# Spreading the expert gates over partitions with TensorE instead of a round trip through DRAM

## The chip, the cores and the metric

The kernel runs on one core of one Trainium2 chip. The metric is the device time of one execution, in microseconds (us). The core has five engines that run side by side: PE (TensorE, matrix products; its weight loads are listed apart as PEld), DVE (VectorE), ACT (ScalarE), POOL (GpSimd) and SP (SyncE, which here only issues DMAs). They wait for each other with semaphores. PE writes only to PSUM, eight banks of 512 float32 in each of 128 partitions; DVE and ACT read PSUM and SBUF.

## The reference

The input `x` has 4 x 2048 tokens of width 256. After a layer norm, two branches see the same normalised tokens `xn`, and the output is `x + attention(xn) + ffn(xn)`. Attention has 16 heads and a softmax over a dot product and a "helical" term. The change is in the other branch:

```python
shared = silu(X @ sW1 + sb1) @ sW2 + sb2
logits = einsum('btd,ed->bte', X, routing_W) + expert_bias
activation = sqrt(softplus(logits))
top_vals, top_idx = top_k(activation, 2)            # of 8 experts
combine = sum(one_hot(top_idx, 8) * top_vals[..., None], axis=-2)
hdn = silu(einsum('nd,edh->enh', Xf, rW1) + rb1[:, None, :])
y = einsum('enh,ehd->end', hdn, rW2) + rb2[:, None, :]
routed = einsum('ne,end->nd', cf, y)
```

So each token has eight gates, of which two are not zero, and expert e's hidden values of a token are weighed with the token's gate e. Hidden width is 128, and there is a shared expert with no gate: nine hidden blocks a token.

## The kernel before

The kernel has four stages, one after the other. `split_weights` loads the weights and splits each into a rounded high part and a low part. `tokens` goes over 16 tiles of 512 tokens: layer norm, the projections to q, k and v, the router, the experts, and a partial output to DRAM. `attention` goes over 64 heads. `project` adds everything up. `tokens` is unrolled for the first and the last four tiles, and a hardware loop of two turns does the eight between.

All matrix products of `tokens` are made from high and low parts: `exact` (L366 to L371) issues six matmuls for one result. Within a tile PE runs this order (`batch`, L399): q/k projection 0 and 1 (`project_qk`, twelve matmuls of 512 columns); the v and router projection of four sub-tiles of 128 tokens (24 matmuls of 264 columns) into `ps_v`, a pair of PSUM banks used in turn; q/k projection 2 and 3; the second layer of the tile before (`second_layer`, four sub-tiles; in each 27 matmuls of 256 columns and one with only 30 rows, L395, for the biases), with the turning of the gates (`turn_gate`) after its third sub-tile; and then the nine hidden blocks, e = 0 to 8, six matmuls of 512 columns each (L435), with the transposes of the next tile (`transpose_x`) after block 4. The hidden blocks take turns in `ps_a`, another pair of banks, so block e waits for ACT to have read block e - 2.

ACT reads each hidden block with silu (L306) and rounds the weighed block to its high part (`round_hid`, L313). Its order is written by hand: silu 0, round 0, silu 1 to 4, the rounding of the next tile's `xt`, then silu e and round e - 4 for e = 5 to 8, then round 5 to 8, a table load, and the next tile's q/k roundings (L289). DVE multiplies the hidden blocks with the gates (`weigh_hid`, L509), makes the low parts (`low_hid`, L513), and has the router.

The gates are computed with tokens on partitions (`gate`, three copies of eight gates and two ones, so 30 columns). The multiplication needs gate e of 512 tokens on all 128 partitions. Before, this went so: PE turns `gate` into 30 rows of 512 tokens (L377, `ps_v` bank 0); ACT copies eight of them to `gate_t` (L300); SP stores them to DRAM (`GS`, L217), waits for the store, and loads them back broadcast to 128 partitions into `gate_b` (L220, two DMAs of 1 MB); DVE waits for the load in L507. Beside it DVE makes `gate_s` (L500, L502), 30 rows which hold the high part of the gates, their low part, and the high part again: their sum over the first two is the whole gate. L395 used it already for the biases.

Semaphores count up over the kernel: `gate_t_ready` (turned), `gate_t_out` (copied), `gate_out` (stored), `gate_in` (loaded), `gate_s_ready` (split), `gated` (a hidden block weighed).

Of the kernel before, what the change touches and what calls it, by code (L numbers as in the profile page):

```python
# [7 lines left out]
F32 = mybir.dt.float32  # L8
# [10 lines left out]
P = 128  # L19
# [29 lines left out]
def split_weights(nc, a):  # L49

    with ExitStack() as ctx:
# [7 lines left out]
        w2_raw = sb("w2_raw", [P, NX, E], F32)  # L59
        b2_raw = sb("b2_raw", [B2_ROWS, E], F32)  # L60
        b2_rounded = sb("b2_rounded", [B2_ROWS, E], F32R)
        w_in, hel_in, small_in = sem("w_in"), sem("hel_in"), sem("small_in")
        hi_done, hel_rounded_done, hel_done, lo_done, hel_out = (
            sem("hi_done"), sem("hel_rounded_done"), sem("hel_done"), sem("lo_done"), sem("hel_out"))
        with nc.Block() as block:

            @block.sync
            def _(sp):
                sp.dma_start(hel_raw[:, :], a["hel_w"]).then_inc(hel_in, 16)
                sp.dma_start(low_row[:, :], a["low_row"]).then_inc(hel_in, 16)  # L70
                sp.dma_start(raw[:, :, :], a["wcat"].rearrange("(c p) n -> p c n", p=P)).then_inc(w_in, 16)
                sp.dma_start(a["ident_sb"][:, :], a["ident"]).then_inc(small_in, 16)
                sp.dma_start(w2_raw[:, :, :], a["w2"]).then_inc(small_in, 16)
                sp.dma_start(b2_raw[:, :], a["b2"]).then_inc(small_in, 16)
                sp.dma_start(a["low_gate"][:, :], a["low_b2"]).then_inc(small_in, 16)
                sp.dma_start(a["bqk_sb"][:, :], a["bqk"]).then_inc(small_in, 16)
                sp.dma_start(a["b1_sb"][:, :], a["b1"]).then_inc(small_in, 16)
                sp.dma_start(a["bvr_sb"][:, :], a["bvr"].partition_broadcast(P)).then_inc(small_in, 16)
                sp.dma_start(a["earlier_sb"][:, :], a["earlier"].partition_broadcast(P)).then_inc(small_in, 16)
                sp.wait_ge(small_in, 8 * 16)  # L80
                sp.wait_ge(hel_done, 1)
                for b in range(B):
                    sp.dma_start(a["WS"][b * H:(b + 1) * H].rearrange("h k n -> k h n"),
                                 hel_split[:, :].bitcast(F32).rearrange("k (h n) -> k h n", h=H)).then_inc(hel_out, 16)
                sp.wait_ge(hel_out, B * 16)

            @block.vector
            def _(dve):
# [13 lines left out]
                last.then_inc(lo_done, 1)  # L102
                dve.wait_ge(small_in, 8 * 16)
                dve.tensor_copy(a["w2_hi"][:, :, :], w2_raw[:, :, :])
                dve.tensor_copy(b2_rounded[:, :], b2_raw[:, :]).then_inc(hi_done, 1)
                dve.wait_ge(hi_done, 2)
# [6 lines left out]
def tokens(nc, a):  # L113

    with ExitStack() as ctx:
# [33 lines left out]
        gate = sb("gate", [P, SUB, 3, NE + 2])  # L149
        gate_t = sb("gate_t", [NE, TOK])  # L150
        gate_r = sb("gate_r", [GB, TOK], F32R)
        gate_s = sb("gate_s", [GB, 2, TOK], F32R)
        gate_b = sb("gate_b", [P, NE, TOK])
        hid = sb("hid", [P, RING, TOK])
# [14 lines left out]
            sem("hidden_ready"), sem("silu_done"), sem("gated"), sem("hid_hi_ready"), sem("hid_lo_ready"), sem("y_mm"), sem("y_ready"))  # L169
        router_step, exp_ready, log_ready, soft_ready, active_ready, gate_ready, gate_t_ready, gate_t_out = (  # L170
            sem("router_step"), sem("exp_ready"), sem("log_ready"), sem("soft_ready"), sem("active_ready"),
            sem("gate_ready"), sem("gate_t_ready"), sem("gate_t_out"))
        gate_r_ready, gate_s_ready = sem("gate_r_ready"), sem("gate_s_ready")
        ln_step, stats_ready, rank_ready = sem("ln_step"), sem("stats_ready"), sem("rank_ready")
        qk_out, pairs_hi_ready, pairs_lo_ready, pairs_out = (
            sem("qk_out"), sem("pairs_hi_ready"), sem("pairs_lo_ready"), sem("pairs_out"))
        gate_out, gate_in = sem("gate_out"), [sem("gate_in0"), sem("gate_in1")]
        v_out, y_out = [sem(f"v_out{j}") for j in range(2)], sem("y_out")
# [5 lines left out]
        with nc.Block() as block:  # L184

            @block.sync
            def _(sp):
# [11 lines left out]
                def batch(b, first, last):  # L199
                    for j in range(TILES):  # L200
# [4 lines left out]
                        for m in range(4):  # L205
# [6 lines left out]
                            if m == 1:  # L212
                                sp.wait_ge(vr_out, (t + 1) * SUB)
                                sp.dma_start(a["VS"][bass.ds(b * H, H), :, j * SUB * D:(j + 1) * SUB * D].rearrange("h p k -> p h k"),
                                             v[:, j % 2].rearrange("p h k d -> p h (k d)")).then_inc(v_out[j % 2], 16)
                        sp.wait_ge(gate_t_out, t + 1)
                        sp.dma_start(a["GS"], gate_t[:, :]).then_inc(gate_out, 16)  # L217
                        sp.wait_ge(gate_out, (t + 1) * 16)
                        for k in range(2):
                            sp.dma_start(gate_b[:, k * 4:(k + 1) * 4, :],  # L220
                                         a["GS"][k * 4:(k + 1) * 4, :].rearrange("(o e) t -> o e t", o=1).broadcast_to([P, 4, TOK])).then_inc(gate_in[k], 16)
                        for part, (tile, ready) in enumerate(((pairs_hi, pairs_hi_ready), (pairs_lo, pairs_lo_ready))):
# [53 lines left out]
            def _(act):  # L276
# [19 lines left out]

                def copy_gate_t(t):
                    act.wait_ge(gate_t_ready, t + 1)
                    wait(act, gate_out, t * 16)
                    act.activation(gate_t[:, :], ps_v[0:NE, 0, :], ACT.Copy).then_inc(gate_t_out, 1)  # L300

                def silu(t, j, e):
# [12 lines left out]
                def batch(b, first, last):  # L315
                    for j in range(TILES):
# [13 lines left out]
                        act.preload_act_table_set(SILU_SET)  # L330
                        if not (first and j == 0):
                            copy_gate_t(t)
                        silu(t, j, 0)
                        round_hid(t, j, 0)
                        for e in range(1, 5):
                            silu(t, j, e)
                        if first and j == 0:
                            copy_gate_t(t)
                        if not (last and j == TILES - 1):
# [13 lines left out]
            def _(pe):  # L353
# [19 lines left out]
                def turn_gate(t):  # L373
# [4 lines left out]
                    mm.then_inc(gate_t_ready, 1)  # L378

                def second_layer(t, j, s):  # L380

# [17 lines left out]
                def batch(b, first, last):  # L399
                    for j in range(TILES):  # L400
# [13 lines left out]
                        project_qk(1)  # L414
                        wait(pe, gate_t_out, t)
                        wait(pe, gate_s_ready, t)
                        for s in range(SUB):
                            wait(pe, vr_out, t * SUB + s - 1 if s >= 2 else t * SUB)
                            exact(ps_v[:, s % 2, 0:VR],
                                  [lambda c, f=f, s=s: f(c, s * P, P) for f in xt],  # L420
                                  [lambda c, w=w: w[:, c, VR_COL:VR_COL + VR] for w in (w_hi, w_lo)]).then_inc(vr_ready, 1)
# [3 lines left out]
                        if not start:  # L425
                            for s in range(SUB):
                                second_layer(t - 1, j - 1, s)
                                if s == 2:
                                    turn_gate(t)
                        for e in range(NX):  # L430
                            if e < 2:
                                pe.wait_ge(qk_lo_ready, t * 4 + 3 + e)
                            else:
                                pe.wait_ge(silu_done, t * NX + e - 1)
                            exact(ps_a[:, e % 2, :],  # L435
                                  [lambda c, w=w, e=e: w[:, c, W1_COL + e * FH:W1_COL + (e + 1) * FH] for w in (w_hi, w_lo)],
                                  [lambda c, f=f: f(c, 0, TOK) for f in xt]).then_inc(hidden_ready, 1)
                            if e == 4:
                                if start:
                                    turn_gate(t)  # L440
                                if not (last and j == TILES - 1):
                                    transpose_x(t + 1)

                batch(0, True, False)
# [7 lines left out]
            def _(dve):  # L452
# [45 lines left out]
                def split_gate(t, j):  # L498
                    dve.wait_ge(gate_t_out, t + 1)
                    dve.tensor_copy(gate_r[:, :], ps_v[0:GB, 0, :]).then_inc(gate_r_ready, 1)  # L500
# [4 lines left out]
                def weigh_hid(t, j, e):  # L505
                    dve.wait_ge(silu_done, t * NX + e + 1)
                    dve.wait_ge(gate_in[(e - 1) // 4], (t + 1) * 16)  # L507
                    slot = hid[:, (j * NX + e) % RING, :]
                    dve.tensor_tensor(slot, slot, gate_b[:, e - 1, :], ALU.mult).then_inc(gated, 1)  # L509

# [593 lines left out]
def project(nc, a):  # L1104
# [92 lines left out]
    "x": (N, E), "wcat": (E, WCOLS), "hel_w": (GROWS, H * 2 * P), "low_row": (GROWS, 1), "ident": (P, P),  # L1197
    "w2": (FH, NX, E), "b2": (B2_ROWS, E), "low_b2": (B2_ROWS, 2), "bqk": (P, 4), "b1": (FH, NX), "bvr": (VR,), "earlier": (NE * NE,), "woT": (E, E),
}
SCRATCH = {  # L1200
    "QS": (NH, 2, D, S), "KS": (NH, 2, D, S), "QE": (NH, 2, 2, D, HALF), "KE": (NH, 2, 2, D, HALF),
    "VS": (NH, P, TB * D), "WS": (NH, GROWS, 2 * P), "OS": (NH, P, 512), "RS": (NH, 4, 512),
    "PART": (N, E), "GS": (NE, TOK),
}


def build(nc):
# [6 lines left out]
    with ExitStack() as ctx:  # L1214
        for name, shape, dt in (("w_hi", [P, EC, WCOLS], F32R), ("w_lo", [P, EC, WCOLS], F32R), ("w2_hi", [FH, NX, E], F32R), ("w2_lo", [FH, NX, E], F32R),
                                ("b2_split", [B2_ROWS, E], F32R), ("low_gate", [B2_ROWS, 2], F32), ("bqk_sb", [P, 4], F32),
                                ("b1_sb", [P, NX], F32), ("bvr_sb", [P, VR], F32), ("earlier_sb", [P, NE * NE], F32)):
# [52 lines left out]
```

## Time and profile before

| | us |
|---|---|
| three runs | 4163.63, 4169.60, 4169.62 (median 4169.6) |
| the profiled execution | 4166.45 |
| its span (first to last record) | 4164.7 |
| `split_weights`, up to the first load of `tokens` | 0 to 44.4 |
| `tokens` | 44.4 to 740.4 |
| `attention` and `project` | 740.4 to 4164.7 |

Engine times are busy times in that one execution. In a timeline, a row gives the start, the duration, the engine, the line, the tile written and the tiles read, and in square brackets how long the engine had been idle before it and who released it. Matmuls overlap: the time that one costs in a stream is the distance from its start to the next one's start, not its duration. PEclk is the clock granted to TensorE, 1.00 for 2.4 GHz and 0.50 for 1.2 GHz. Buffer numbers are left out of names, so that `sb_w_hi` is the high part of either weight.

### The profile page before, as it was taken

How to read it: one execution, taken by the hardware profiler on the slowest of the kernel's cores; microseconds unless marked ns; L12 is line 12 of the kernel's file. 1: busy time of each engine (PE TensorE's matmuls, PEld its weight loads, DVE VectorE, ACT ScalarE, POOL GpSimd, SP SyncE). 2: the span in 40 equal slices, each digit the busy share in tenths (PEclk: the TensorE clock that was granted, in tenths of full speed). 3: DMA queues.
4: the chain of work that ended last, by engine and by line, in shares of the span. 5: the costliest groups of instructions: out<-in, count | busy, mean ns of one | idle time of the engine just before them, and what ended most of it. 6: DMA issues, size and time to landing. Idle time of an engine off the chain costs nothing. (4 is left out here: it accounts for less than half of the span.)

```text
span 4164.7 us, 62963 instructions
## 1 busy us (share of the span) xinstructions
PE 3865.6 (93%) x21986; PEld 2650.7 (64%) x21986; DVE 2582.2 (62%) x3443; ACT 2645.6 (64%) x2914; POOL 107.9 (3%) x59
## 2 busy tenths in 40 slices
PE   3999999499999999999999999999999999999955
PEld 2887888366666666666666666666666666666634
DVE  4666665566666666666666666666666666666512
ACT  2555555277677777677777777777777776776720
POOL 0111111000000000000000000000000000000000
PEclk9999999699999999999999999999999999999988
DMA  6565655355544544444455545544444455545336
GB/s 194 181 204 176 202 182 184 80 109 110 109 105 104 107 103 104 101 103 100 102 110 109 110 102 106 107 101 105 103 100 100 105 110 109 108 100 108 84 104 238
DMA packets 263184, 508.35 MB, mean 122 GB/s; under 512 B 68659, under 2 KB 157521, under 8 KB 252625
## 3 DMA queue, kind: packets, MB, share of 16 engines
q1 hardware_dynamic: 254642, 498.79, 50.0%
q10 hardware_dynamic: 8448, 8.39, 0.6%
q8 instruction: 50, 0.82, 0.1%
q14 instruction: 44, 0.35, 0.0%
HBM read 188.40 MB, written 116.26 MB: 73 GB/s over the span
## 5 line engine op out<-in xcount | busy, mean ns | idle before, releaser
L783 ACT ACTIVATE sb_probs<-ps_attention 128x1024 f32<-128x1024 f32 x2048 | 1970.0, 1027 | 931.8 <-PE ps_attention L828 879.2
L828 PE MATMUL ps_attention<-sb_qa,sb_ka 128*128 128x512 f32 x4096 | 1315.0, 402 | 4.3 <-DMA sb_qb<-sb_shift_lo 4.3
L828 PE MATMUL ps_attention<-sb_qb,sb_kb 114*128 114x512 f32 x4096 | 1289.0, 396 | 0.0
L828 PEld LDWEIGHTS ps_attention<-sb_qa,sb_ka 128*128 128x128 f32 x4096 | 756.0, 189 | 375.5 <-issue 217.7
L840 PE MATMUL ps_attention<-sb_probs,sb_v_ones 128*32 128x512 f32 x8192 | 942.5, 595 | 0.0
L828 PEld LDWEIGHTS ps_attention<-sb_qb,sb_kb 114*128 114x128 f32 x4096 | 775.8, 189 | 180.5
L840 PEld LDWEIGHTS ps_attention<-sb_probs,sb_v_ones 128*32 128x32 f32 x8192 | 289.9, 109 | 455.5 <-issue 327.0
L947 DVE COPY sb_q_own<-ps_attention 128x512 f32<-128x512 f32 x128 | 88.5, 691 | 405.4 <-PE ps_attention L852 405.4
L999 DVE TENSOR_REDUCE sb_row_max<-ps_attention 128x8 f32<-128x1024 f32 x128 | 156.4, 1222 | 77.9 <-PE ps_attention L869 77.9
L947 DVE COPY sb_k_mate<-ps_attention 128x512 f32<-128x512 f32 x128 | 88.6, 692 | 179.5 <-PE ps_attention L852 179.5
L947 DVE COPY sb_q_mate<-ps_attention 128x512 f32<-128x512 f32 x128 | 88.5, 691 | 178.5 <-PE ps_attention L852 178.5
L869 PE MATMUL ps_attention<-sb_kb,sb_qb 48*128 48x128 f32 x1024 | 143.7, 282 | 54.0 <-DVE sb_k_mate L947 47.9
L869 PEld LDWEIGHTS ps_attention<-sb_kb,sb_qb 48*128 48x128 f32 x1024 | 125.0, 189 | 105.4 <-DVE sb_k_mate L947 73.5
L370 PE MATMUL ps_tokens<-sb_xt_hi,sb_w_hi 128*128 128x512 f32 x416 | 172.4, 414 | 14.8 <-ACT sb_hid L306 8.1
L306 ACT ACTIVATE sb_hid<-ps_tokens,sb_b_sb 128x512 f32<-128x512 f32 x144 | 99.1, 688 | 123.2 <-PE ps_tokens L370 120.8
L947 DVE COPY sb_k_own<-ps_attention 128x512 f32<-128x512 f32 x128 | 88.5, 692 | 141.2 <-PE ps_attention L852 141.2
L370 PE MATMUL ps_tokens<-sb_xt_hi,sb_w_lo 128*128 128x512 f32 x416 | 167.9, 404 | 0.0
L370 PE MATMUL ps_tokens<-sb_xt_lo,sb_w_hi 128*128 128x512 f32 x416 | 167.8, 403 | 0.0
L388 PE MATMUL ps_tokens<-sb_w_hi,sb_hid_hi 128*128 128x256 f32 x576 | 167.1, 290 | 0.0
L392 PE MATMUL ps_tokens<-sb_w_hi,sb_hid_lo 128*128 128x256 f32 x576 | 162.4, 282 | 0.8 <-DVE sb_hid_lo L513 0.8
L389 PE MATMUL ps_tokens<-sb_w_lo,sb_hid_hi 128*128 128x256 f32 x576 | 161.9, 281 | 0.0
L1165 PE MATMUL ps_project<-sb_wo,sb_normed 128*128 128x256 f32 x256 | 78.3, 473 | 80.8 <-DVE sb_normed L1181 80.8
(130 smaller groups left out, 4126.8 us busy)
## 6 DMA issues: line engine op xcount, KB each, us to landing
sb_ka<-sb_k_high SPq DMA_DIRECT2D x256, 256.0 KB, 4.9
sb_gate_b<-GS SPq DMA_DIRECT2D x32, 1024.0 KB, 6.3
sb_qa<-sb_q_high SPq DMA_DIRECT2D x128, 256.0 KB, 3.5
sb_qa<-sb_q_low SPq DMA_DIRECT2D x128, 256.0 KB, 4.7
sb_qb<-sb_q_high SPq DMA_DIRECT2D x128, 256.0 KB, 5.6
sb_kb<-sb_k_low SPq DMA_DIRECT2D x128, 256.0 KB, 6.0
sb_q_src<-QE SPq DMA_DIRECT2D x128, 128.0 KB, 5.5
sb_k_src<-KE SPq DMA_DIRECT2D x128, 128.0 KB, 2.5
```

The source lines that it names most:

```text
L306: act.activation(hid[:, (j * NX + e) % RING, :], ps_a[:, e % 2, :], ACT.Silu, bias=a["b1_sb"][:, e:e + 1]).then_inc(silu_done, 1)
L370: mm = pe.matmul(out, lhs[l](c), rhs[r](c), start=(k == 0), stop=(k == len(terms) - 1))
L388: pe.matmul(out, hid_hi[:, e, s * P:(s + 1) * P], w2_hi[:, e, :], start=(e == 0), stop=False)
L389: pe.matmul(out, hid_hi[:, e, s * P:(s + 1) * P], w2_lo[:, e, :], start=False, stop=False)
L392: pe.matmul(out, hid_lo[:, e, s * P:(s + 1) * P], w2_hi[:, e, :], start=False, stop=False)
L783: act.activation(probs[:, tb % (2 * GROUP), half * HALF:(half + 1) * HALF], ps_s[:, BUF[k], :], ACT.Exp, scale=0.125).then_inc(exp_done, 1)
L828: mm = pe.matmul(ps_s[:, BUF[k], c * 512:(c + 1) * 512], rows[K][s][0:depth, tb * P:(tb + 1) * P], rows[Q][s][0:depth, at:at + 512], start ...
L840: mm = pe.matmul(ps_o[32 * c:32 * c + 32, :], v_ones[:, s, tb, :], probs[:, tb % (2 * GROUP), c * 512:(c + 1) * 512], start=(tb == 0), sto ...
L869: mm = pe.matmul(ps_s[:, SPARE_BUF, r * P:(r + 1) * P], q[:, blk * P:(blk + 1) * P], sample, start=True, stop=True)
L947: dve.tensor_copy(dst[:, chunk * 512:(chunk + 1) * 512], ps_h).then_inc(hel_out, 1)
L999: dve.tensor_reduce(row_max[:, 0, part * half:(part + 1) * half], ps_s[:, SPARE_BUF, :].rearrange("p (r t) -> p r t", r=half), AX.X, ALU.m ...
L1165: mm = pe.matmul(ps[:, t % 2, s // 2, (s % 2) * E:(s % 2 + 1) * E], normed[:, t % 2, c, s * P:(s + 1) * P], wo[:, c, :], start=(c == 0), s ...
```

## The change

The store, the wait and the broadcast load are gone, with ACT's copy and the tensors `gate_t`, `gate_b` and `GS`. Instead a constant matrix `select` of 30 x 8 x 128 is loaded once; its slice e has a one in rows e and 10 + e of every column, and zeros else. A matmul with that slice as weights and `gate_s` as the moving operand writes gate e, high and low part summed, to all 128 partitions of a `ps_v` bank, and DVE multiplies from there.

```diff
@@ split_weights
+                sp.dma_start(select_raw[:, :, :], a["sel"]).then_inc(small_in, 16)
...
-                sp.wait_ge(small_in, 8 * 16)
+                sp.wait_ge(small_in, 9 * 16)
...
+                dve.tensor_copy(a["select"][:, :, :], select_raw[:, :, :])
@@ tokens, SP
-                        sp.wait_ge(gate_t_out, t + 1)
-                        sp.dma_start(a["GS"], gate_t[:, :]).then_inc(gate_out, 16)
-                        sp.wait_ge(gate_out, (t + 1) * 16)
-                        for k in range(2):
-                            sp.dma_start(gate_b[:, k * 4:(k + 1) * 4, :],
-                                         a["GS"][k * 4:(k + 1) * 4, :].rearrange("(o e) t -> o e t", o=1).broadcast_to([P, 4, TOK])).then_inc(gate_in[k], 16)
@@ tokens, ACT
-                        if not (first and j == 0):
-                            copy_gate_t(t)
...
-                        if first and j == 0:
-                            copy_gate_t(t)
@@ tokens, PE
+                def spread_gate(t, j, e):
+                    if e == 1:
+                        pe.wait_ge(gate_s_ready, t + 1)
+                    elif e > 2:
+                        pe.wait_ge(gated, t * NE + e - 2)
+                    pe.matmul(ps_v[:, e % 2, :], a["select"][:, e - 1, :], gate_s[:, j % 2, :], start=True, stop=True).then_inc(gate_b_ready, 1)
...
-                        wait(pe, gate_t_out, t)
                         wait(pe, gate_s_ready, t)
+                        wait(pe, gated, t * NE)
...
+                        else:
+                            turn_gate(t)
                         for e in range(NX):
...
+                            if e > 1:
+                                spread_gate(t, j, e - 1)
                             if e == 4:
-                                if start:
-                                    turn_gate(t)
                                 if not (last and j == TILES - 1):
                                     transpose_x(t + 1)
+                        spread_gate(t, j, NE)
@@ tokens, DVE
                 def split_gate(t, j):
-                    dve.wait_ge(gate_t_out, t + 1)
+                    dve.wait_ge(gate_t_ready, t + 1)
...
-                    dve.wait_ge(gate_in[(e - 1) // 4], (t + 1) * 16)
+                    dve.wait_ge(gate_b_ready, t * NE + e)
                     slot = hid[:, (j * NX + e) % RING, :]
-                    dve.tensor_tensor(slot, slot, gate_b[:, e - 1, :], ALU.mult).then_inc(gated, 1)
+                    dve.tensor_tensor(slot, slot, ps_v[:, e % 2, :], ALU.mult).then_inc(gated, 1)
```

PE, from hidden block 8 of a tile to the first q/k projection of the next. Before:

```order
L370 MATMUL ps_tokens<-sb_xt_hi,sb_w_hi 128x512 [waits silu_done]
L370 MATMUL ps_tokens<-sb_xt_hi,sb_w_lo 128x512
L370 MATMUL ps_tokens<-sb_xt_lo,sb_w_hi 128x512
L370 MATMUL ps_tokens<-sb_xt_hi,sb_w_hi 128x512
L370 MATMUL ps_tokens<-sb_xt_hi,sb_w_lo 128x512
L370 MATMUL ps_tokens<-sb_xt_lo,sb_w_hi 128x512
L370 MATMUL ps_tokens<-sb_xt_hi,sb_w_hi 128x512 [waits xt_lo_ready,xt_hi_ready]
```

And now, where L355 is the same `exact` and L370 is the matmul of `spread_gate`:

```order
L370 MATMUL ps_tokens<-sb_gate_s,sb_select 128x512 [waits gated]
L355 MATMUL ps_tokens<-sb_xt_hi,sb_w_hi 128x512 [waits silu_done]
L355 MATMUL ps_tokens<-sb_xt_hi,sb_w_lo 128x512
L355 MATMUL ps_tokens<-sb_xt_lo,sb_w_hi 128x512
L355 MATMUL ps_tokens<-sb_xt_hi,sb_w_hi 128x512
L355 MATMUL ps_tokens<-sb_xt_hi,sb_w_lo 128x512
L355 MATMUL ps_tokens<-sb_xt_lo,sb_w_hi 128x512
L370 MATMUL ps_tokens<-sb_gate_s,sb_select 128x512 [waits gated] x2
L355 MATMUL ps_tokens<-sb_xt_hi,sb_w_hi 128x512 [waits xt_lo_ready,xt_hi_ready]
```

One spread stands behind each of the hidden blocks 2 to 8, and an eighth behind the last: six of them are ahead of the end of block 8, and two behind it.

PE, in the first tile, from the last q/k projection to the first hidden block, and then behind block 4. Before:

```order
L370 MATMUL ps_tokens<-sb_xt_lo,sb_w_hi 128x512
L377 MATMUL ps_tokens<-sb_ident,sb_gate 30x128 [waits vr_out,gate_ready]
L377 MATMUL ps_tokens<-sb_ident,sb_gate 30x128 x3
L361 MATMUL ps_tokens<-sb_ident,sb_xn 128x128 [waits qk_lo_ready,xn_ready]
L361 MATMUL ps_tokens<-sb_ident,sb_xn 128x128 x7
L370 MATMUL ps_tokens<-sb_xt_hi,sb_w_hi 128x512 [waits silu_done]
```

And now:

```order
L355 MATMUL ps_tokens<-sb_xt_lo,sb_w_hi 128x512
L362 MATMUL ps_tokens<-sb_ident,sb_gate 30x128 [waits vr_out,gate_ready]
L362 MATMUL ps_tokens<-sb_ident,sb_gate 30x128 x3
L355 MATMUL ps_tokens<-sb_xt_hi,sb_w_hi 128x512 [waits qk_lo_ready]
L355 MATMUL ps_tokens<-sb_xt_hi,sb_w_lo 128x512
```

The first piece stands behind hidden block 4, the second ahead of hidden block 0: the turn of the gates moved ahead of all hidden blocks of that tile.

## Rows read from the trace of the kernel before

**Rows 1.** Windows: length; PE, PEld, DVE, ACT, POOL; clock, DMA share, GB/s.
```profile
44.40:740.40 696.00, 632.13 (x3680) 545.03 (x3680) 421.77 (x1008) 365.27 (x578) 107.28 (x53) 0.97 0.58 182
331.30:344.90 13.60, 13.60 (x64) 11.19 (x64) 7.80 (x12) 8.73 (x13) 0.00 (x0) 1.00 0.72 248
```

**Rows 2.** Timeline of PE, end of the hidden blocks to the stall.
```profile
344.77 0.39 PE L370 MATMUL ps_tokens<-sb_xt_hi,sb_w_hi 128*128 128x512 f32 x1
...
348.89 0.28 PE L370 MATMUL ps_tokens<-sb_w_lo,sb_xt_hi 128*128 128x264 f32 x1
351.51 0.39 PE L370 MATMUL ps_tokens<-sb_w_hi,sb_xt_hi 128*128 128x264 f32 x1 [2.34 <-DVE sb_logit L489]
```

**Rows 3.** Timeline of ACT, the same stretch.
```profile
344.98 0.69 ACT L306 ACTIVATE sb_hid<-ps_tokens,sb_b_sb 128x512 f32<-128x512 f32 x1 [0.17 <-PE ps_tokens L370]
345.56 2.71 ACT L313 ACTIVATE sb_hid_hi<-sb_hid 128x512 fp32r<-128x512 f32 x5
348.28 1.28 ACT L318 ACT_TABLE_LOAD   x1
349.58 1.26 ACT L289 ACTIVATE sb_qk_hi<-ps_tokens,sb_bqk_sb 128x512 fp32r<-128x512 f32 x2
```

**Rows 4.** Timeline of DVE, the same stretch.
```profile
346.83 0.69 DVE L509 TENSOR_TENSOR sb_hid<-sb_hid,sb_gate_b 128x512 f32<-128x512 f32 x1
...
350.30 0.75 DVE L479 SCALAR_TENSOR_TENSOR sb_qk_lo<-ps_tokens,sb_bqk_sb,sb_qk_hi 128x512 fp32r<-128x512 f32 x1 [0.38 <-ACT sb_qk_hi L289]
...
351.30 0.16 DVE L489 TENSOR_TENSOR sb_logit<-ps_tokens,sb_bvr_sb 128x8 f32<-128x8 f32 x1
```

**Rows 5.** Timeline of PE around 30-row matmuls of the second layer.
```profile
318.88 0.38 PE L395 MATMUL ps_tokens<-sb_b_split,sb_gate_s 30*128 30x256 f32 x1
...
319.41 0.28 PE L389 MATMUL ps_tokens<-sb_w_lo,sb_hid_hi 128*128 128x256 f32 x1
...
322.38 0.28 PE L392 MATMUL ps_tokens<-sb_w_hi,sb_hid_lo 128*128 128x256 f32 x1
322.58 0.38 PE L395 MATMUL ps_tokens<-sb_b_split,sb_gate_s 30*128 30x256 f32 x1
```

**Rows 6.** Timeline of PE in hidden block 0: neighbours in a stream.
```profile
331.64 0.40 PE L370 MATMUL ps_tokens<-sb_xt_hi,sb_w_lo 128*128 128x512 f32 x1
331.87 0.39 PE L370 MATMUL ps_tokens<-sb_xt_lo,sb_w_hi 128*128 128x512 f32 x1
```

**Rows 7.** Groups by line over 56 to 740: operations of DVE on 512 columns.
```profile
L509 DVE TENSOR_TENSOR sb_hid<-sb_hid,sb_gate_b 128x512 f32<-128x512 f32 x128 | 87.8, 687 | 26.5 <-ACT sb_hid L306 20.8 <-DMA sb_gate_b<-GS 4.5
L495 DVE TENSOR_TENSOR sb_y<-ps_tokens,sb_x 128x512 f32<-128x512 f32 x32 | 22.1, 689 | 35.2 <-PE ps_tokens L395 35.2
```

**Rows 8.** Timeline of PE: the stall of two neighbouring tiles.
```profile
269.24 0.39 PE L370 MATMUL ps_tokens<-sb_w_hi,sb_xt_hi 128*128 128x264 f32 x1 [2.33 <-DVE sb_logit L489]
...
309.84 0.59 PE L370 MATMUL ps_tokens<-sb_w_hi,sb_xt_hi 128*128 128x264 f32 x1 [2.34 <-DVE sb_logit L489]
```

**Rows 9.** Windows of PE behind two of the stalls: length, busy, clock, DMA, GB/s.
```profile
187.00:191.00 4.00, 3.99 (x17) 0.61 0.50 139
...
269.20:273.20 4.00, 3.89 (x21) 1.00 0.49 141
```

**Rows 10.** Timelines of the first tile: PE, then DVE, then ACT.
```profile
75.39 0.79 PE L370 MATMUL ps_tokens<-sb_xt_hi,sb_w_hi 128*128 128x512 f32 x1 [4.06 <-ACT sb_hid L306]
...
95.24 0.63 PE L370 MATMUL ps_tokens<-sb_xt_hi,sb_w_hi 128*128 128x512 f32 x1
...
76.66 0.40 DVE L573 SCALAR_TENSOR_TENSOR sb_gate<-sb_rank,sb_active 128x32 f32<-128x32 f32 x3
...
90.53 1.90 DVE L509 TENSOR_TENSOR sb_hid<-sb_hid,sb_gate_b 128x512 f32<-128x512 f32 x3 [4.50 <-DMA sb_gate_b<-GS]
...
100.96 1.26 ACT L289 ACTIVATE sb_qk_hi<-ps_tokens,sb_bqk_sb 128x512 fp32r<-128x512 f32 x2
```

**Rows 11.** SP's waits in the first 60 us.
```profile
SPq L83 <- DMA sb_earlier_sb<-earlier: 1.6, 1, 1.6
```

More of the change, by code:

```diff
@@ L60, in split_weights @@
         b2_raw = sb("b2_raw", [B2_ROWS, E], F32)
+        select_raw = sb("select_raw", [B2_ROWS, NE, P], F32)
         b2_rounded = sb("b2_rounded", [B2_ROWS, E], F32R)
@@ L102, in _ @@
                 last.then_inc(lo_done, 1)
-                dve.wait_ge(small_in, 8 * 16)
+                dve.wait_ge(small_in, 9 * 16)
                 dve.tensor_copy(a["w2_hi"][:, :, :], w2_raw[:, :, :])
+                dve.tensor_copy(a["select"][:, :, :], select_raw[:, :, :])
                 dve.tensor_copy(b2_rounded[:, :], b2_raw[:, :]).then_inc(hi_done, 1)
@@ L149, in tokens @@
         gate = sb("gate", [P, SUB, 3, NE + 2])
-        gate_t = sb("gate_t", [NE, TOK])
         gate_r = sb("gate_r", [GB, TOK], F32R)
         gate_s = sb("gate_s", [GB, 2, TOK], F32R)
-        gate_b = sb("gate_b", [P, NE, TOK])
         hid = sb("hid", [P, RING, TOK])
@@ L169, in tokens @@
             sem("hidden_ready"), sem("silu_done"), sem("gated"), sem("hid_hi_ready"), sem("hid_lo_ready"), sem("y_mm"), sem("y_ready"))
-        router_step, exp_ready, log_ready, soft_ready, active_ready, gate_ready, gate_t_ready, gate_t_out = (
+        router_step, exp_ready, log_ready, soft_ready, active_ready, gate_ready, gate_t_ready, gate_b_ready = (
             sem("router_step"), sem("exp_ready"), sem("log_ready"), sem("soft_ready"), sem("active_ready"),
-            sem("gate_ready"), sem("gate_t_ready"), sem("gate_t_out"))
+            sem("gate_ready"), sem("gate_t_ready"), sem("gate_b_ready"))
         gate_r_ready, gate_s_ready = sem("gate_r_ready"), sem("gate_s_ready")
@@ L176, in tokens @@
             sem("qk_out"), sem("pairs_hi_ready"), sem("pairs_lo_ready"), sem("pairs_out"))
-        gate_out, gate_in = sem("gate_out"), [sem("gate_in0"), sem("gate_in1")]
         v_out, y_out = [sem(f"v_out{j}") for j in range(2)], sem("y_out")
@@ L295, in pairs_of @@
                     last_copy.then_inc(done, 1)
[L297 to L300, printed above, removed]
                 def silu(t, j, e):
@@ L1197 @@
     "x": (N, E), "wcat": (E, WCOLS), "hel_w": (GROWS, H * 2 * P), "low_row": (GROWS, 1), "ident": (P, P),
-    "w2": (FH, NX, E), "b2": (B2_ROWS, E), "low_b2": (B2_ROWS, 2), "bqk": (P, 4), "b1": (FH, NX), "bvr": (VR,), "earlier": (NE * NE,), "woT": (E, E),
+    "w2": (FH, NX, E), "b2": (B2_ROWS, E), "low_b2": (B2_ROWS, 2), "sel": (B2_ROWS, NE, P), "bqk": (P, 4), "b1": (FH, NX), "bvr": (VR,), "earlier": (NE * NE,), "woT": (E, E),
 }
@@ L1202 @@
     "VS": (NH, P, TB * D), "WS": (NH, GROWS, 2 * P), "OS": (NH, P, 512), "RS": (NH, 4, 512),
-    "PART": (N, E), "GS": (NE, TOK),
+    "PART": (N, E),
 }
@@ L1215, in build @@
         for name, shape, dt in (("w_hi", [P, EC, WCOLS], F32R), ("w_lo", [P, EC, WCOLS], F32R), ("w2_hi", [FH, NX, E], F32R), ("w2_lo", [FH, NX, E], F32R),
-                                ("b2_split", [B2_ROWS, E], F32R), ("low_gate", [B2_ROWS, 2], F32), ("bqk_sb", [P, 4], F32),
+                                ("b2_split", [B2_ROWS, E], F32R), ("low_gate", [B2_ROWS, 2], F32), ("select", [B2_ROWS, NE, P], F32R), ("bqk_sb", [P, 4], F32),
                                 ("b1_sb", [P, NX], F32), ("bvr_sb", [P, VR], F32), ("earlier_sb", [P, NE * NE], F32)):
@@ L1252 @@
     low_b2[2 * (NE + 2):, 1] = -1.0
+    sel = np.zeros((B2_ROWS, NE, P), f)
+    for e in range(NE):
+        sel[e, e], sel[NE + 2 + e, e] = 1.0, 1.0
     arrays = {
@@ L1257 @@
         "hel_w": hel_w.reshape(GROWS, -1), "low_row": low_row, "ident": np.eye(P, dtype=f),
-        "w2": np.concatenate([g("ffn_sW2")[None], g("ffn_rW2")]).transpose(1, 0, 2), "b2": np.concatenate([b2, b2, b2]), "low_b2": low_b2,
+        "w2": np.concatenate([g("ffn_sW2")[None], g("ffn_rW2")]).transpose(1, 0, 2), "b2": np.concatenate([b2, b2, b2]), "low_b2": low_b2, "sel": sel,
         "bqk": np.concatenate([g("attn_bq"), g("attn_bk")]).reshape(4, P).T,
```

## The prediction, made before the changed kernel was run

> **What bounds the kernel now.** I read the windows of the stages first, because shares over the whole span mix stages with different limits. The tokens stage is 696 of 4165 us, and PE is busy for 632 of them; over the hidden blocks of a tile PE is busy for 13.60 of 13.60 us [rows 1]. Then the timelines of the three engines over one tile boundary. PE goes from hidden block 8 straight into the next tile's projections at 344.77, finishes two sub-tiles of the v projection, the last matmul starting at 348.89, and stands still until 351.51: a stall of 2.34 us, the only one in a tile [rows 2]. Who ends it is seen backwards: the logits of sub-tile 0 at 351.30, behind `qk_lo` at 350.30 [rows 4], which waited for ACT's `qk_hi` at 349.58. ACT was late because it takes silu 8 at 344.98, rounds blocks 4 to 8 until 348.28, and loads a table [rows 3]. So a tile is PE's stream from 351.51 to the end of block 8, and then a tail of 351.51 - 344.77 = 6.74 us that ACT and DVE set, in which PE has 2.34 us to spare. A tile takes 309.84 - 269.24 = 40.60 us, or, where the clock falls behind the stall, 351.51 - 309.84 = 41.67 us [rows 2, 8].
>
> The round trip through DRAM, which the change takes out, is in this chain in one tile only. DVE's 128 multiplications by the gates waited 20.8 us in total for ACT, and 4.5 us, once, for the broadcast load [rows 7]; that once is the first tile, where the gates are turned late [rows 10].
>
> **What a spread costs on PE.** The trace has no 30-row matmul of 512 columns, but it has 64 of 256 columns, L395, one in each pass of the second layer. From one to the next is 322.58 - 318.88 = 3.70 us. In between stand 27 matmuls of 128 rows; from 319.41 to 322.38 there are 25 steps, 0.119 us each, so the 27 take 3.21 and the one with 30 rows 0.49 us [rows 5]. That is four times its neighbours'. Two neighbours of 512 columns are 0.23 us apart [rows 6], 0.11 more than two of 256. A spread with a 128-row matmul before and behind it therefore costs 0.49 + 0.11 = 0.60 us. The floor is the plain step, 0.23 us, and nothing at all would need a reason that the trace doesn't show; the upper bound is 0.49 + 0.23 = 0.72, if the switch and a full stream don't overlap. I take 0.60, since L395 is the same form with the same moving and stationary types and only the columns differ.
>
> **The sum, part by part.**
>
> *Six spreads inside the hidden blocks, tiles 1 to 15.* Spreads 1 to 6 of a tile are issued ahead of the end of block 8. PE has no idle time there [rows 1], so nothing hides them: 6 x 0.60 = 3.6 us, 15 x 3.6 = 54.0 us.
>
> *Two spreads behind block 8.* They push PE's next projections back by 0.60 + 0.23 = 0.83 us (the second one follows a matmul of its own form). The tail doesn't start with them: silu 8 waits for block 8, and multiplication 7, which needs spread 7, comes about half a us behind block 8 now as before. Multiplication 8 stood at 346.83 [rows 4], 2 us behind block 8, when spread 8 is long done. So these two come out of the 2.34 us, which shrink to 1.5 us: cost 0. The new wait of the v projection for `gated` ends with multiplication 8 at 347.5, 2.8 us behind block 8; PE gets there 3.6 us behind it. If the cover were gone they would cost 12 us.
>
> *The waits for `gated` inside the blocks.* Behind a waiting spread stand the next hidden block and with it ACT's silu, so one late multiplication would hold all three. Steps are now 2.0 us instead of 1.39. The tightest is spread 6, which waits for multiplication 4, which stands behind the next tile's `xt_lo`: counted from the start of block 5, transposes and ACT's rounding put `xt_lo` at 1.3 to 2.5 us and multiplication 4 at 2.5 to 3.1, and PE reaches spread 6 at 5.4. Cost 0.
>
> *DVE.* The multiplication reads its second operand from PSUM instead of SBUF. One of both kinds is there at the same size: 687 ns from SBUF twice, 689 ns for `sb_y` with one operand in PSUM [rows 7]. 0.
>
> *ACT's copy, the DMAs, SP's queue.* The copy sits in idle time of ACT; `gate_s` comes 0.6 us sooner to a consumer that isn't late. SP's sixteen pair stores and the store of y, which stood behind the wait for the gates, go out earlier, and 2 MB a tile are no longer written. Nothing on the chain waits for either. 0.
>
> *The first tile.* The turn of the gates now precedes block 0 and waits for the gates, done at 77.06. Before, blocks 0 and 1 ran meanwhile, but then PE waited 4.06 us for silu, and later 4 us more behind the broadcast load, and block 8's stream ended at 95.24 [rows 10]. Now: turn until about 79.0 at the low clock, which a wait of 9 us will bring as that of 4.06 did; blocks 0 and 1 until 83.5, partly at the low clock; the other seven blocks and the transposes are 13.5 less two blocks of 1.4, so 10.7 us [rows 1], and six spreads 3.6: 97.8. ACT's first `qk_hi` of tile 1 then starts 349.58 - 344.77 = 4.81 us later [rows 2, 3], at 102.6 in place of 100.96 [rows 10]: +1.6 us, with the 4.5 us of the load already given back in it.
>
> *The start.* `sel` is 0.12 MB among the small loads, for whose last SP waits 1.6 us before it stores the split weights [rows 11]. At the 248 GB/s of [rows 1] it is 0.5 us, on the path: +0.5. The extra cast of DVE is under other loads.
>
> *The clock.* Behind 7 of the 15 stalls the granted clock of the next 4 us was under 1.00, as 0.61 at 187; behind the others it was 1.00 at once, as at 269 [rows 9]. A tile with the fall is 41.67 - 40.60 = 1.07 us longer: 7.5 us in all. The stall shrinks by a third, so I expect most falls to go: between 0 and -7.5, I take -5.
>
> Sum: 54.0 + 1.6 + 0.5 - 5 = +51.1 on the profiled execution's 4166.45 us: 4217.6, rounded to 4218. That execution lies between the three runs (4163.6 and twice 4169.6), so I add nothing to come to the median. Its own range: 0.50 to 0.72 a spread makes 45 to 65, the clock 0 to -7.5: 4205 to 4233.
>
> **Rivals.**
>
> *A spread costs a plain step.* Then 6 x 0.23 x 15 = 20.7; the first tile ends 2.2 us sooner than above, -0.6; +0.5; the stall only shrinks to 1.9, clock -2: 4185. For it: nothing in 30 rows makes the stream shorter or longer, and some of L395's extra could belong to its place at the end of an accumulation. Against: the two steps from 318.88 to 319.41 take 0.53 us where two plain ones take 0.24 [rows 5], so neighbours pay too, and it is so in every pass. The Trainium skill states such a rule (TensorE: Matmul & The Clock Gate, section Why this matters for your kernels): a single matmul with 32 rows takes the same time as one with 128. By that rule alone the sum would be the 4185 of this rival; the trace's 0.49 against 0.119 us speaks for the larger price.
>
> *The spreads run beside the hidden blocks, and the kernel is not slower.* One mechanism: a matmul of 30 rows overlaps its neighbours and moves PE by almost nothing. The round trip's loss in the first tile comes back (97.8 - 3.6 = 94.2, so -2.0 against before), the clock falls go (-7.5), and +0.5: 4157. It decides below 9.0 / 90 = 0.10 us a spread. For it only the idle rows of the array; against it L395.
>
> *The double buffer couples PE and DVE.* If `spread` e waits for multiplication e - 2 by 1 us once in each tile, at spread 5 or 6 behind `xt_lo`, 15 us are added: 4232. For it: DVE has hardly an idle gap from block 5 on. Against: the 2.3 us of room above.
>
> **How the numbers follow.** Forecast 0.74; plain step 0.12; coupling 0.10; beside 0.04. What lies within 0.2% (8 us) can't be told from no change. Faster 0.02 and same 0.03 come from the last rival; all others are slower: 0.95. The range of 4197 to 4237 holds the forecast's own and the coupling, and reaches half way to the plain step, which is left out.
>
> **What would show it.** In the profile of the changed kernel: with each spread, a block's start comes 2.0 us behind the last block's instead of 1.4; a tile of 44.2 us between stalls; stalls of 1.5 us with `sb_logit` still the releaser; fewer stretches of low clock; no wait of PE for `sb_hid`. The forecast is wrong if the step around a spread is near 0.3, if ACT's table load starts more than 3.6 us behind block 8, or if PE waits for multiplications.

## The result, and the profile after

The changed kernel takes 4216.6 us (median of four runs, 4214.0 to 4220.8) and the kernel before 4168.2 us in runs beside it: a ratio of 1.0119, 95% interval 1.0102 to 1.0137. It is slower by 48.5 us. The profiled execution took 4216.16 us with a span of 4214.4, 49.7 more than before.

The windows of the stages in the changed kernel (length; busy time of PE, PEld, DVE, ACT, POOL; clock, DMA share, GB/s) say where:

```profile
44.90:790.00 745.10, 694.24 (x3808) 548.85 (x3808) 426.50 (x1008) 355.60 (x562) 107.12 (x53) 0.99 0.41 125
790.00:4214.40 3424.40, 3233.59 (x18306) 2106.43 (x18306) 2142.37 (x2425) 2280.62 (x2337) 0.58 (x3) 0.98 0.49 108
```

Attention and projection take 3424.4 us, and took 4164.7 - 740.2 = 3424.5 (their first record stood at 740.2). All of the change is in the tokens stage, with 0.5 us ahead of it. The DMA rate fell from the 182 GB/s of [rows 1] to 125, and the granted clock rose from 0.97 to 0.99, and yet the stage is longer. The timeline of PE shows the first spread of a tile with its neighbours:

```profile
308.46 0.40 PE L355 MATMUL ps_tokens<-sb_xt_lo,sb_w_hi 128*128 128x512 f32 x1
308.79 0.49 PE L370 MATMUL ps_tokens<-sb_gate_s,sb_select 30*128 30x512 f32 x1
309.20 0.50 PE L355 MATMUL ps_tokens<-sb_xt_hi,sb_w_hi 128*128 128x512 f32 x1
309.54 0.39 PE L355 MATMUL ps_tokens<-sb_xt_hi,sb_w_lo 128*128 128x512 f32 x1
```

From 308.46 to 309.54 are 1.08 us where two plain steps would take 0.46: the spread costs 0.62 us, and its own duration of 0.49 hides that the neighbours' steps are longer too. These are the stalls of two neighbouring tiles, and the two spreads behind block 8 of the first of them:

```profile
284.05 0.39 PE L355 MATMUL ps_tokens<-sb_w_hi,sb_xt_hi 128*128 128x264 f32 x1 [1.47 <-DVE sb_logit L484]
...
321.37 0.40 PE L355 MATMUL ps_tokens<-sb_xt_lo,sb_w_hi 128*128 128x512 f32 x1
321.69 0.72 PE L370 MATMUL ps_tokens<-sb_gate_s,sb_select 30*128 30x512 f32 x2
322.35 0.50 PE L355 MATMUL ps_tokens<-sb_xt_hi,sb_w_hi 128*128 128x512 f32 x1
...
328.33 0.39 PE L355 MATMUL ps_tokens<-sb_w_hi,sb_xt_hi 128*128 128x264 f32 x1 [1.47 <-DVE sb_logit L484]
```

A tile takes 44.28 us, against 40.60 in [rows 8]; the stall is 1.47 us and not 2.34, still ended by the logits. ACT has the same order as in [rows 3], and the same distances:

```profile
321.80 0.69 ACT L295 ACTIVATE sb_hid<-ps_tokens,sb_b_sb 128x512 f32<-128x512 f32 x1 [0.82 <-PE ps_tokens L355]
322.38 2.70 ACT L302 ACTIVATE sb_hid_hi<-sb_hid 128x512 fp32r<-128x512 f32 x5
325.11 1.28 ACT L307 ACT_TABLE_LOAD   x1
326.40 1.26 ACT L283 ACTIVATE sb_qk_hi<-ps_tokens,sb_bqk_sb 128x512 fp32r<-128x512 f32 x2
```

From silu 8 to `qk_hi` are 4.60 us, and were 4.60. ACT's idle gap ahead of silu 8 grew from 0.17 to 0.82 us: it waits for PE more than before, and gives nothing back.

The first tile shows the early turn of the gates, which waits 9.05 us for DVE and runs at the low clock (granted clock 0.50 from 78.4 to 80.4); and the hardware loop shows, where it jumps back, two gaps in which PE waits for nothing that the profile knows:

```profile
78.40 1.91 PE L362 MATMUL ps_tokens<-sb_ident,sb_gate 128*30 128x128 f32 x8 [9.05 <-DVE sb_gate L568]
...
413.77 0.68 PE L355 MATMUL ps_tokens<-sb_xt_hi,sb_w_hi 128*128 128x512 f32 x1 [2.78 <-issue]
417.04 0.59 PE L355 MATMUL ps_tokens<-sb_xt_hi,sb_w_lo 128*128 128x512 f32 x1 [1.30 <-issue]
```

The clock behind the stalls of tiles 1, 2 and 15 (windows of PE: length, busy, clock, DMA, GB/s); behind the eleven stalls between tile 2 and tile 15 it was 1.00 too. Only tile 1 still pays for a fall: it takes 151.17 - 105.32 = 45.85 us.

```profile
105.30:109.30 4.00, 3.91 (x16) 0.67 0.51 148
151.10:155.10 4.00, 3.87 (x21) 1.00 0.51 142
...
732.10:736.10 4.00, 3.92 (x22) 1.00 0.52 145
```

**The account.** Between the stall of tile 1 and that of tile 15 lie fourteen tiles. Before they took 686.02 - 102.89 = 583.1 us, now 732.12 - 105.32 = 626.8.

| part | us |
|---|---|
| start and first tile, up to the stall of tile 1 (102.89 to 105.32) | +2.4 |
| six spreads in each of 14 tiles, 3.69 a tile | +51.7 |
| six tiles between 2 and 15 that lost their clock before and keep it now | -6.7 |
| the tile with the loop's jump | -1.3 |
| six spreads in tile 15, to the end of the stage | +3.7 |
| sum; the spans differ by 49.7, the last 0.1 lies in the later stages | +49.8 |

### The profile page after: what moved, and what is told of

It reads as the page before. It is cut to its first block and busy times, and to the rows that moved or that the text cites. A ratio compares the mean times of both kernels' runs of the same rounds, so it can differ in the third digit from the quotient of the medians.

```text
span 4214.4 us, 63186 instructions
## 1 busy us (share of the span) xinstructions
PE 3927.8 (93%) x22114; PEld 2655.3 (63%) x22114; DVE 2587.0 (61%) x3444; ACT 2636.2 (63%) x2898; POOL 107.9 (3%) x59
## 5 line engine op out<-in xcount | busy, mean ns | idle before, releaser
L355 PE MATMUL ps_tokens<-sb_xt_hi,sb_w_hi 128*128 128x512 f32 x416 | 179.7, 432 | 5.2 <-issue 2.8
L355 PE MATMUL ps_tokens<-sb_xt_hi,sb_w_lo 128*128 128x512 f32 x416 | 166.2, 399 | 1.3 <-issue 1.3
L355 PE MATMUL ps_tokens<-sb_xt_lo,sb_w_hi 128*128 128x512 f32 x416 | 166.2, 399 | 0.0
```

Of the source, the lines that this page charges most:

```text
L355: mm = pe.matmul(out, lhs[l](c), rhs[r](c), start=(k == 0), stop=(k == len(terms) - 1))
```

## The experiments

All were timed beside runs of the kernel before, whose median was between 4165.0 and 4166.1 us.

**1. All rows filled.** `gate_s`, `select` and the bias rows get zero rows, so that spreads and bias matmuls have 128 rows (an extract; the bias array `b2` is filled up in the same way):

```diff
+PAD_ROWS = 128
+SPREAD_ROWS = 128
+BIAS_ROWS = 128
...
-        gate_s = sb("gate_s", [GB, 2, TOK], F32R)
+        gate_s = sb("gate_s", [PAD_ROWS, 2, TOK], F32R)
...
+                dve.memset(gate_s[:, :, :].bitcast(F32), 0.0)
...
-    sel = np.zeros((B2_ROWS, NE, P), f)
+    sel = np.zeros((SPREAD_ROWS, NE, P), f)
```

> The changed kernel, with gate_s, select and the bias rows b2 filled up with zero rows from 30 to 128 rows; the result is the same sums. Theory S (switch): a 30-row matmul between 128-row ones costs 0.4 us more than a plain step because the row form changes; then a spread costs 0.23 instead of 0.62 us and each bias matmul 0.12 instead of 0.49, so a tile is 44.29 - 6 x 0.39 - 4 x 0.37 = 40.5 us, the stall 1.9 us, and the time 4160 to 4168. Rival F (form of the group): the extra belongs to a matmul that stands alone in its accumulation group or ends it, whatever its rows; then the tile stays 44.3 us and the time 4217.

Measured: 4162.8 us, ratio to before 0.9993 (0.9984 to 1.0003). The timeline of PE around a spread:

```profile
292.76 0.39 PE L358 MATMUL ps_tokens<-sb_xt_lo,sb_w_hi 128*128 128x512 f32 x1
292.99 0.39 PE L373 MATMUL ps_tokens<-sb_gate_s,sb_select 128*128 128x512 f32 x1
293.22 0.39 PE L358 MATMUL ps_tokens<-sb_xt_hi,sb_w_hi 128*128 128x512 f32 x1
```

The step is the plain 0.23 us with the same accumulation group, the same waits and the same place. Rival F falls: the rows make the price. A tile that kept its clock took 40.62 us, the stall 1.86. Part of the 3.67 us that a tile is shorter than with 30 rows comes from its four bias matmuls, which the kernel before could have had too; experiment 4 tells the two apart.

**2. How many rows.**

> The changed kernel with gate_s, select and b2 filled up with zeros to 66 rows. Theory S with one form for everything above half the array: tile 40.5 us as with 128 rows, 4160 to 4168. Rival P (price by rows left idle): 66 rows take away about a third of the extra, tile about 43 us, 4198.

> The changed kernel with gate_s, select and b2 filled up with zeros to 64 rows. Theory S with another form for up to half the array: the full price remains, tile 44.3 us, 4217. Rival P (price by rows left idle): as with 66 rows, tile about 43 us, 4198.

Measured, one run each: 66 rows 4163.2 us, 64 rows 4216.4 us. The stalls of neighbouring tiles, first with 66 rows:

```profile
267.41 0.39 PE L358 MATMUL ps_tokens<-sb_w_hi,sb_xt_hi 128*128 128x264 f32 x1 [1.86 <-DVE sb_logit L487]
308.08 0.40 PE L358 MATMUL ps_tokens<-sb_w_hi,sb_xt_hi 128*128 128x264 f32 x1 [1.86 <-DVE sb_logit L487]
```

and with 64 rows:

```profile
286.36 0.39 PE L358 MATMUL ps_tokens<-sb_w_hi,sb_xt_hi 128*128 128x264 f32 x1 [1.47 <-DVE sb_logit L487]
330.67 0.39 PE L358 MATMUL ps_tokens<-sb_w_hi,sb_xt_hi 128*128 128x264 f32 x1 [1.47 <-DVE sb_logit L487]
```

40.67 and 44.31 us. Rival P falls: 64 rows cost all that 30 rows do, and 66 rows nothing. The Trainium skill (TensorEngine Tiling (Array Packing), section Tiling Modes) lists row tilings of 32, 64 and 128 rows and says that changing the mode drains the engine; the jump between 64 and 66 rows, and none between 30 and 64, agrees with that. No run shows the drain itself.

**3. What is paid, the matmul or the change of form.** Every spread is issued twice in a row, the second with the semaphore.

```diff
+                    pe.matmul(ps_v[:, e % 2, :], a["select"][:, e - 1, :], gate_s[:, j % 2, :], start=True, stop=True)
                     pe.matmul(ps_v[:, e % 2, :], a["select"][:, e - 1, :], gate_s[:, j % 2, :], start=True, stop=True).then_inc(gate_b_ready, 1)
```

> The changed kernel with every spread matmul issued twice in a row. Theory S (the extra is paid for changing the row form): the second one costs a plain step of 0.23 us, a tile is 44.29 + 6 x 0.23 = 45.7 us, the stall 1.0 us, and the time 4216 + 22 = 4238. Rival I (each 30-row matmul pays for itself): the second costs 0.62 like the first, a tile is 48.0 us, and the time 4272.

Measured: 4237.5 us (ratio 1.0171, 1.0154 to 1.0188). Timeline of PE:

```profile
314.23 0.40 PE L355 MATMUL ps_tokens<-sb_xt_lo,sb_w_hi 128*128 128x512 f32 x1
314.55 0.49 PE L370 MATMUL ps_tokens<-sb_gate_s,sb_select 30*128 30x512 f32 x1
314.89 0.39 PE L371 MATMUL ps_tokens<-sb_gate_s,sb_select 30*128 30x512 f32 x1
315.21 0.50 PE L355 MATMUL ps_tokens<-sb_xt_hi,sb_w_hi 128*128 128x512 f32 x1
315.54 0.39 PE L355 MATMUL ps_tokens<-sb_xt_hi,sb_w_lo 128*128 128x512 f32 x1
```

From 314.23 to 315.54 are 1.31 us: less two plain steps 0.85 for two spreads, so the second adds 0.23. A tile took 45.64 us. The 0.39 us over the plain step are paid for going to the short form and back, and once for two matmuls as for one.

**4. The same in the kernel before.** Only the 64 bias matmuls are filled up to 128 rows (the edits to `gate_s` and `b2` of experiment 1).

> The kernel before, with gate_s and the bias rows b2 filled up with zero rows to 128. Theory S: each of the 64 bias matmuls costs 0.12 instead of 0.49 us, all of them on PE's path: -24 us, 4144, and a tile without a clock fall takes 40.60 - 1.48 = 39.1 us. Rival F: no change, 4168.

Measured: 4156.1 us, ratio 0.9978 (0.9969 to 0.9988): faster, but by 9.4 and not 24 us. The step of a bias matmul did fall to 0.12 us:

```profile
192.30 0.28 PE L395 MATMUL ps_tokens<-sb_w_hi,sb_hid_lo 128*128 128x256 f32 x1
192.42 0.28 PE L398 MATMUL ps_tokens<-sb_b_split,sb_gate_s 128*128 128x256 f32 x1
192.54 0.28 PE L391 MATMUL ps_tokens<-sb_w_hi,sb_hid_hi 128*128 128x256 f32 x1
```

The stalls of four tiles, and the windows behind the first and the third of them, show what took the rest:

```profile
223.78 0.39 PE L373 MATMUL ps_tokens<-sb_w_hi,sb_xt_hi 128*128 128x264 f32 x1 [2.34 <-DVE sb_logit L492]
264.57 0.39 PE L373 MATMUL ps_tokens<-sb_w_hi,sb_xt_hi 128*128 128x264 f32 x1 [2.33 <-DVE sb_logit L492]
...
475.62 0.39 PE L373 MATMUL ps_tokens<-sb_w_hi,sb_xt_hi 128*128 128x264 f32 x1 [2.34 <-DVE sb_logit L492]
514.86 0.39 PE L373 MATMUL ps_tokens<-sb_w_hi,sb_xt_hi 128*128 128x264 f32 x1 [2.34 <-DVE sb_logit L492]
...
223.80:227.80 4.00, 3.93 (x16) 0.65 0.49 143
...
475.70:479.70 4.00, 3.93 (x22) 1.00 0.53 156
```

A tile that keeps its clock takes 39.24 us, 1.36 less than before; one that loses it 40.4 to 40.8 (41.5 behind the loop's jump). In the profiled execution the clock fell behind 12 of the 15 stalls, where in that of the kernel before it fell behind 7, though thirteen of the stalls are as long as before, 2.34 us. With four cheaper matmuls a tile the clock fell more often, and about half of the gain, 16 x 1.36 = 21.8 us, was lost again. What in the shorter tile makes it fall more often was not tried.

This run is also the fair measure for experiment 1, as both have the same bias matmuls. There a tile took 40.62 - 39.24 = 1.38 us more, which is six plain steps of 0.23, and the median was 4162.8 against 4156.1 us. So with all rows filled the spreads are cheap but not free, and the change still doesn't pay.

**5. Filling the stall.** Four matmuls whose result nobody reads stand behind hidden block 8, in the kernel before, and in that of experiment 4.

```diff
+                        for k in range(4):
+                            pe.matmul(ps_v[:, 1, :], w_hi[:, 0, 0:P], xt_hi[:, j % 2, 0, :], start=True, stop=True)
```

> The kernel before, with four more 128-row matmuls of 512 columns behind hidden block 8 of each tile, whose result nobody reads. They fill 4 x 0.23 = 0.92 us of PE's stall of 2.34 us, as the changed kernel's spreads 7 and 8 do. Theory C (the clock falls hang on the stall's length): the stall is 1.4 us, the six falls between tiles 2 and 15 go as they did in the changed kernel, each tile takes 40.60 us, and the time falls by about 7 us, to 4159. Rival: something else in the changed kernel kept the clock up; then the falls stay and the time is 4166 as before, or some us more.

> The kernel before with the bias matmuls filled up to 128 rows and the four filling matmuls. With 128 rows alone the trace showed tiles of 39.24 us where the clock stays and 40.78 us where it falls, and it fell behind 12 of 15 stalls. Theory C: with a stall of 1.4 us no tile loses its clock, each takes 39.2 us, and the time is 4165.6 - 15 x 1.36 - 7 = 4138. Rival: the falls stay, and the time is 4156 as with 128 rows alone.

Measured: 4160.9 us for the first, ratio 0.9986 (0.9977 to 0.9996), and 4139.7 us for the second, ratio 0.9940 (0.9924 to 0.9957), lower than both kernels of this case. The stalls of two tiles, first in the one, then in the other:

```profile
265.79 0.39 PE L370 MATMUL ps_tokens<-sb_w_hi,sb_xt_hi 128*128 128x264 f32 x1 [1.40 <-DVE sb_logit L491]
306.38 0.39 PE L370 MATMUL ps_tokens<-sb_w_hi,sb_xt_hi 128*128 128x264 f32 x1 [1.40 <-DVE sb_logit L491]
```

```profile
259.85 0.39 PE L373 MATMUL ps_tokens<-sb_w_hi,sb_xt_hi 128*128 128x264 f32 x1 [1.39 <-DVE sb_logit L494]
299.08 0.39 PE L373 MATMUL ps_tokens<-sb_w_hi,sb_xt_hi 128*128 128x264 f32 x1 [1.39 <-DVE sb_logit L494]
```

Between the stalls of tile 1 and tile 15 every tile but two took 40.6 us in the first and 39.2 us in the second. The two are the one of the loop's jump and the one behind it (42.51 and 41.20 us): there PE stood for 5.12 and 5.42 us, and the granted clock of the next 4 us was 0.50. Behind the 1.4 us stalls of tiles 5 and 15 in the first kernel, and of tiles 2 and 5 in the second, it was 1.00. Useless work in a wait that another engine ends made the kernel faster, because PE then kept its clock. The stall's end did not move: 0.92 us of matmuls took 0.94 us of waiting away.

**6. What the round trip was worth.** The kernel before without it: no copy, no store, no load; DVE multiplies with a constant, so the result leaves out the gates.

```diff
-                        sp.dma_start(a["GS"], gate_t[:, :]).then_inc(gate_out, 16)
...
-                    dve.wait_ge(gate_in[(e - 1) // 4], (t + 1) * 16)
...
+                dve.memset(gate_b[:, :, :], 0.25)
```

> The kernel before without the round trip of the gates: no copy by ACT, no store, no broadcast load, and DVE multiplies with a constant 0.25 in place of the gates (the routed part of the result is left out of its true weighing). Theory D (the round trip is paid in the first tile only): the first tile is about 4 us shorter, the steady tiles stay at 40.60 us, and the time is 4160 to 4164. Rival R (2 MB a tile less traffic and a shorter SP queue help every tile): steady tiles are shorter by 0.5 us or more, and the time is 4157 or less.

Measured: 4159.5 us, ratio 0.9983 (0.9973 to 0.9992), 0.5 us below the expected interval. The stalls of tiles 1, 5 and 6:

```profile
97.87 0.59 PE L360 MATMUL ps_tokens<-sb_w_hi,sb_xt_hi 128*128 128x264 f32 x1 [3.53 <-DVE sb_logit L478]
...
262.29 0.39 PE L360 MATMUL ps_tokens<-sb_w_hi,sb_xt_hi 128*128 128x264 f32 x1 [2.34 <-DVE sb_logit L478]
302.88 0.39 PE L360 MATMUL ps_tokens<-sb_w_hi,sb_xt_hi 128*128 128x264 f32 x1 [2.34 <-DVE sb_logit L478]
```

The first tile is 102.89 - 97.87 = 5.0 us shorter, and a steady tile takes 40.59 us as before. Taking the round trip away, with nothing in its place, is worth 6.6 us in the medians (3 to 11 by the interval), of which 5.0 are located in the first tile. Where the other 1.6 lie is open: 1.6 us is less than the interval's width, and the profiled execution was the fastest of ten, with five tiles longer for their clock where the kernel before has seven. A steady tile gains nothing from less traffic, so rival R falls.

**7. The two spreads behind block 8.** They are left out, the other six stay.

```diff
-                            if e > 1:
+                            if 1 < e < NX - 1:
                                 spread_gate(t, j, e - 1)
...
-                        spread_gate(t, j, NE)
...
-                    dve.wait_ge(gate_b_ready, t * NE + e)
+                    if e < NE - 1:
+                        dve.wait_ge(gate_b_ready, t * (NE - 2) + e)
```

> The changed kernel without spreads 7 and 8 of each tile: the two behind hidden block 8. DVE multiplies blocks 7 and 8 with what spreads 5 and 6 left in the banks, so two experts get another's gates. Theory H (these two are hidden in PE's stall): a tile that keeps its clock stays at 44.3 us, the stall is 2.3 us again, some clock falls of 1 to 1.5 us come back, and the time is 4216 to 4224. Rival (all eight spreads are on the path): a tile is 44.29 - 0.86 = 43.4 us, and the time 4203.

Measured: 4218.5 us (ratio 1.0126, 1.0110 to 1.0143), which can't be told from the changed kernel's 4216.6 (single runs went from 4213.7 to 4223.8 and from 4214.0 to 4220.8). Two pairs of neighbouring stalls:

```profile
286.27 0.39 PE L355 MATMUL ps_tokens<-sb_w_hi,sb_xt_hi 128*128 128x264 f32 x1 [2.22 <-DVE sb_logit L483]
330.56 0.39 PE L355 MATMUL ps_tokens<-sb_w_hi,sb_xt_hi 128*128 128x264 f32 x1 [2.23 <-DVE sb_logit L483]
...
555.49 0.59 PE L355 MATMUL ps_tokens<-sb_w_hi,sb_xt_hi 128*128 128x264 f32 x1 [2.24 <-DVE sb_logit L483]
600.83 0.39 PE L355 MATMUL ps_tokens<-sb_w_hi,sb_xt_hi 128*128 128x264 f32 x1 [2.22 <-DVE sb_logit L483]
```

A tile that keeps its clock takes 44.29 us with or without them; they are hidden. With stalls of 2.2 us again, three of the tiles between 2 and 15 were longer, by 1.05 to 1.45 us (one of them is the second pair), beside the one of the jump; in the kernel before there were six. With experiment 4, where equal stalls brought more falls, this shows that the length of the stall is not all that decides how often the clock falls.

## Why the prediction was right, and where its terms were off

*The bound.* PE's stream up to block 8 and a tail that ACT and DVE set: right. The tail's 4.60 us on ACT did not change, the stalls are still ended by `sb_logit`, and experiments 5 and 7 put work into the stall and took it out without moving a steady tile.

*A spread at 0.60 us from the bias matmul of another width:* measured 0.62, 3.69 us a tile against 3.6; over 15 tiles 55.4 against 54.0. The choice between it and the plain step of 0.23 us, which made the rival at 4185, was decided by one view: the distance between two bias matmuls in a pass, not their duration. The prediction also took the second of two spreads in a row at a plain step, since it follows one of its own form, without a row that showed it; experiment 3 showed it. That the number of rows makes the extra, and where the limit lies, is in experiments 1 and 2.

*Two spreads behind block 8 at no cost, stall 1.5 us:* right, 1.47, and experiment 7.

*No coupling by the double buffer:* right. No wait of PE for `sb_hid` is in the trace, and DVE waits for the spreads instead (73 us in total between 100 and 740 us, all off the path).

*DVE from PSUM:* 687 ns before, 685 now.

*The first tile and the start, +1.6 and +0.5:* 2.4 together, 0.3 more. The start is 0.5 and the tile from its first q/k matmul 1.6, both as foreseen; the rest is the first load of `x`, which came 0.3 us later against the start of the stage than before, a term that the prediction did not have.

*The clock, -5:* the term was mis-sized. Of the seven falls the six between tiles 2 and 15 went, which is -6.7, and the one in tile 1 stayed. So the clock gave nearly the whole of the 7.5 us that the prediction had as the far end of its estimate. The tile with the loop's jump gave 1.3 more, a term that it did not have. The forecast is 1.4 us too low in the spreads, 0.3 too low in the start, and 3.0 too high in the clock and the jump: the sum came within 1 us of the measured 4216.6 partly because the errors cancel, and that much of it is luck.

*The range and the chances* have two slips that did not matter: half way from the forecast's lower end of 4205 to the plain step's 4185 is 4195, not 4197, and faster and same have 0.05 together where the rival that they come from has 0.04.

*The upside.* The prediction gave the round trip 4.5 us in the first tile only. Experiment 6 measured 5.0 there, and nothing in a steady tile. The change put fifteen times 3.7 us of PE time in place of one wait.

## What to carry to other kernels

Before a transfer is replaced by work, see how often its landing ended a wait: here once in 128 multiplications, so nearly the whole price of the replacement was loss. Price a small matmul by the distance between its neighbours' starts, and try filling its contraction with zero rows: from 64 to 66 rows this changed form cost 0.39 us less each time. Where PE is bound and has one short stall per turn, look at the granted clock behind it before and after any gain; a saving elsewhere can be given back there.

## What the runs showed of the hardware that was not expected

- A matmul with 30 or 64 rows in a stream of 128-row ones costs 0.62 us at 512 columns where one with 66 or 128 rows costs 0.23; a second one right behind it costs 0.23.
- The clock fell to its lower level of 1.2 GHz behind 7 of the 15 stalls of the kernel before, which are 2.00 to 2.34 us long, and behind 12 of 15 when each tile was 1.36 us shorter; behind stalls of 1.4 to 1.5 us it did not fall in any later tile, but in the changed kernel it fell once, in tile 1, behind a stall of 1.47 us. One fall cost a tile 1.0 to 1.6 us, and more behind the loop's jump.
- Where the loop jumps back, PE stood without a recorded cause for 4.12 us in the kernel before, for 2.78 and 1.30 in the changed one; the place and the size differed from kernel to kernel. What causes it was not tried.
